# Casting expert weights one expert ahead on ScalarE, and splitting the input loads over two queues, in an attention and expert-layer kernel

## The chip, the cores and the metric

The kernel runs on one core of one Trainium2 chip. The metric is the device time of one execution in microseconds (us). Three runs of the kernel before the change gave a median of 178.97 us (178.81 to 179.06).

## What is computed

All data is fp32. `x` and `ctx` have the shape (8, 128, 256): 8 batch entries, 128 rows, 256 positions. There are 16 heads of 8 rows each. The reference, cut to what matters:

```python
kv  = einsum('bhil,bhjl->bijhl', ctx, ctx)              # 8x8 products per head and position
y   = irfft(rfft(kv, 512) * rfft(ssm_kernel, 512))[..., :256] + kv * D
x   = x + einsum('bijhl,bhil->bjhl', y, layernorm(x))   # causal convolution, then the query
z   = layernorm(x)                                      # 1024 tokens of 256
top2 of softmax(z @ Wr)                                 # 8 experts, weights renormalised
out = x + sum_i w_i * ((silu(z @ Wg[i]) * (z @ Wu[i])) @ Wd[i])
```

## The kernel before the change

The program is written engine by engine: each engine has its own list of instructions in a fixed order, and semaphores join them. A wait therefore also holds everything behind it in the same list.

**First stage (heads).** The causal convolution of a head is a product with a Toeplitz matrix. ScalarE writes the reversed filter into `kpad`, VectorE adds the skip weight to it (line 630), and a DMA from ScalarE's queue puts it into device memory (line 451); SyncE then loads one Toeplitz tile `toep` for each head, four in flight (lines 336 and 342). Inputs are loaded as 16 tiles of 128 KB on SyncE's queue, x and ctx alternating in four groups of two (line 333). For each group of four heads TensorE transposes ctx and the queries (`transpose_c`, `transpose_q`), and ScalarE evacuates them into the rings `kx` and `qx` (`evacuate_k`, `evacuate_q`; the latter also writes `qT`). The queries are the normalised x with positions reversed; VectorE makes all eight tiles (`query`, line 623).

For each head h there is a chain over four engines. GpSimd multiplies pairs of ctx rows into `kv` (`products`, line 298; VectorE does it for head 0); it may start once the convolution of head h-4 is done. ScalarE copies a part of it for wrap-around (`wrap`, line 305). TensorE does the convolution into one of two PSUM buffers (`convolve`, lines 924 to 926); it needs the product, the wrap, the Toeplitz tile, and VectorE to be done with the buffer two heads earlier. VectorE multiplies by the query out of PSUM (`weighted`, line 667) and reduces (`summed`, line 586).

VectorE's list is `beside(h)`, `weighted(h)`, `summed(h-1)` for h from 0 to 15. `beside` holds side work: at h = 6, 10 and 14 it makes the routing logits and the choice of two experts for one group (`group_logits`, `group_members`, `add_x`), among others the two-input operations that write `chosen` (line 696) and `member` (line 699), one waiting for the other. At h = 13 it adds a constant to a variance (`var`, line 599), and at h = 14 it refines the reciprocal root (`reciprocal_root`, lines 604 to 608). `add_x(g)` frees a PSUM bank for which TensorE's `begin(g+1)` waits.

**Expert weights.** Weights of each of the 8 experts are split in two parts for products of nearly fp32 accuracy: ScalarE casts the raw weights into `w_hi` (`split_hi`, line 480), GpSimd subtracts to get `w_lo` (`split_lo`, line 400). SyncE loads the raw weights into three buffers, so expert e+3 is loaded after the split of expert e. GpSimd's list has the splits of experts 0 to 5 behind the products of heads 5, 7, 9, 11, 13 and 15, and those of experts 6 and 7 after them. ScalarE's list puts each cast behind the wrap of the head whose product goes just ahead of that split:

```python
split_hi(0); wrap(6); evacuate_k(2); wrap(7); split_hi(1); evacuate_q(2); wrap(8, 9); split_hi(2); wrap(10)
```

**Between the stages** VectorE ends the second layernorm group by group (`variance`, `reciprocal_root`, `shifts`), counts the tokens of each expert and computes which rows go to which of 23 blocks. ScalarE normalises, and rows go to device memory.

**Second stage (blocks).** GpSimd gathers 128 rows for each block, TensorE multiplies with the split weights, and GpSimd scatters the results (lines 417 to 435); the last step adds both choices to x.

At the start GpSimd's list has 13 instructions that fill constants used only from head 6 on (lines 375 to 394), and TensorE runs a loop of 12 matmuls without use to keep its clock (`keep_clock`, line 878), then a small product for the router (`wr_ps`) that VectorE copies (line 635).

Of the kernel before, what the change touches and what calls it, by code (L numbers as in the profile page):

```python
# [28 lines left out]
ALU = mybir.AluOpType  # L29
# [3 lines left out]
P = 128  # L33
# [3 lines left out]
def xattn_moe_kernel(nc, x, ctx, ssm, skip, w_route, w_gate, w_up, w_down, out):  # L37
# [5 lines left out]
    K = 2  # L43
# [22 lines left out]
    CLOCK0, CLOCK1, CLOCK2 = 12, 6, 4  # L66
# [16 lines left out]
    with ExitStack() as stack:  # L83
# [159 lines left out]
        s_xn = sem("s_xn")  # L243
        s_xnd = [sem(f"s_xnd{i}") for i in range(NG)]
# [84 lines left out]
        def _(sp):  # L329
            for g in range(NG):  # L330
                for sems, dst, src in ((s_x, X, x), (s_ctx, C, ctx)):
                    for n in (2 * g, 2 * g + 1):
                        sp.dma_start(dst[:, n, :], tile_rows(src, n)).then_inc(sems[g], 16)  # L333
            sp.wait_ge(s_kpd, 16)
            for h in range(4):
                sp.dma_start(toep[:, h, :], toeplitz[:, h, :]).then_inc(s_toep[h], 16)
            for e in range(RAWS):
                load_raw(sp, slice(e, e + 1), RAW[e])
            load_after = {9: 3, 11: 4, 13: 5, 15: 6}
            for h in range(4, H):  # L340
                sp.wait_ge(s_conv, h - 3)
                sp.dma_start(toep[:, h % 4, :], toeplitz[:, h, :]).then_inc(s_toep[h % 4], 16)
# [21 lines left out]
        def _(pool):  # L364
# [10 lines left out]
            nc.gpsimd.memset(member[:], 0.0).then_inc(s_const, 1)  # L375

            def iota(dst, pattern, base=0, rows=0):
                nc.gpsimd.iota(dst, pattern, base=base, channel_multiplier=rows,
                               allow_small_or_imprecise_dtypes=True).then_inc(s_const, 1)

            iota(iota_e[:], [[0, B], [1, E]])
            iota(iota_b[:], [[1, NBLK]])
            iota(tri[:], [[1, E], [-1, E]])
            iota(full[:], [[0, E], [P, T // P]])
            iota(iota_rb[:], [[-1, P]])
            iota(iota_bp[:], [[P, NBLK]])
            iota(part[:], [[0, 1]], rows=1)
            iota(tile_at[:], [[0, K], [P, B], [0, NBLK]])
            iota(spare[:], [[P, NBLK]], base=K * T, rows=1)
            pool.wait_ge(s_const, 12)  # L390
            nc.gpsimd.affine_select(out=before[:], in_=ones[:], compare_op=ALU.is_gt, fill=0.0, base=0,
                                    pattern=[[1, P]], channel_multiplier=-1).then_inc(s_const, 1)
            nc.gpsimd.tensor_scalar(tri[:], tri[:], 0.0, None, ALU.is_gt).then_inc(s_const, 1)
            nc.gpsimd.tensor_scalar(iota_bp[:], iota_bp[:], SNAP, None, ALU.add).then_inc(s_const, 1)
# [9 lines left out]
            for h in range(1, H):  # L404
                if h >= 4:
                    pool.wait_ge(s_conv, h - 3)
# [33 lines left out]
        def _(act):  # L440
# [45 lines left out]

            take_root(0)
            evacuate_k(0)
            evacuate_q(0)
            evacuate_k(1)  # L490
            wrap(1)
            take_root(1)
            wrap(2, 3)
            evacuate_q(1)
            wrap(4, 5)
            split_hi(0)
            wrap(6)
            evacuate_k(2)
            wrap(7)
            split_hi(1)  # L500
            evacuate_q(2)
            wrap(8, 9)
            split_hi(2)
# [3 lines left out]
            split_hi(3)  # L507
            evacuate_q(3)
            wrap(12, 13)
            split_hi(4)  # L510
# [3 lines left out]
            split_hi(5)  # L514
            normalise(0, slice(0, 4))
            split_hi(6)
            take_root(3)
            normalise(1, PAIR[2])
            split_hi(7)
# [45 lines left out]
        def _(dve):  # L565
# [61 lines left out]
            dve.wait_ge(s_x[0], 2 * 16)  # L627
            first = statistics(PAIR[0])
            dve.wait_ge(s_flt, 2 * 16)
            tt(kpad[:, L - 1:L], flt[:, 0:1], skip_sb[:], ALU.add).then_inc(s_kpa, 1)  # L630
            settle(first)
            settle(aggregate(PAIR[0], 0))
            variance(PAIR[0], 0)
            dve.wait_ge(s_route, 1)
            nc.vector.tensor_copy(wr_c, wr_ps).then_inc(s_wrc, 1)
            for n in reciprocal_root(PAIR[0], 0, 0):
                settle(n)
# [12 lines left out]
            for n in reciprocal_root(slice(2, B), 0, 1):  # L650
                settle(n)
# [448 lines left out]
```

## Time and profile before

| What | Value |
|---|---|
| Median of three runs | 178.97 us |
| The profiled execution | 178.55 us |
| Its span, first to last instruction | 176.8 us |
| Mean granted TensorE clock, share of full speed | 0.878 |
| Busy: TensorE, VectorE, ScalarE, GpSimd | 126.2, 112.3, 68.3, 95.9 us |

PE is TensorE, PEld its weight load, DVE VectorE, ACT ScalarE, POOL GpSimd and SP SyncE; a q behind the name is the engine's own issuing of DMAs. A row of the timeline gives the start in us from the start of the span, the duration, the engine, the line, the operation, the tile that is written and those that are read, and in brackets the idle time before it with what ended it. A row of instruction groups gives the count, then busy us in all and the mean in ns, then the idle time ahead of them. Where an engine stands still inside an instruction, that counts as the instruction's duration.

### The profile page before, as it was taken

What the parts mean: (1) busy time and instruction counts of PE and PEld (TensorE: products, weight loads), DVE (VectorE), ACT (ScalarE), POOL (GpSimd) and SP (SyncE); (2) the same over time, 40 slices, a digit from 0 to 9 for tenths busy, and PEclk for the clock granted to TensorE, in tenths of its full rate; (3) what the DMA queues carried; (4) which work ended last, traced back from release to release, by engine and by line L of the source; (5) the groups of instructions that cost most, each with busy time, mean ns of one, the idle gap of its engine ahead of it and who ended that gap; (6) DMA issues with size and microseconds to landing.
All of it is one profiled execution on the core that took longest, in us unless ns stands there. A gap on an engine that the chain in (4) does not pass through costs nothing.

```text
span 176.8 us, 2671 instructions
## 1 busy us (share of the span) xinstructions
PE 126.2 (71%) x654; PEld 89.1 (50%) x655; DVE 112.3 (63%) x296; ACT 68.3 (39%) x160; POOL 95.9 (54%) x93
## 2 busy tenths in 40 slices
PE   4926999997994976040039899999999999990000
PEld 1413656563453643040024488888888888870000
DVE  0376798994799699998998454453544444430353
ACT  4071043544091341436080244645564555551000
POOL 8280506685959677061704765777777774444000
PEclk9996999996999999655556999999999999999555
DMA  3769951456175241031010331423333343012795
GB/s 96 213 191 202 365 160 36 94 189 190 34 217 141 85 133 49 0 119 39 22 59 22 98 94 58 118 90 108 103 110 97 89 109 98 36 53 89 207 324 181
DMA packets 18136, 20.86 MB, mean 118 GB/s; under 512 B 2288, under 2 KB 16656, under 8 KB 18128
## 3 DMA queue, kind: packets, MB, share of 16 engines
q1 hardware_dynamic: 14976, 14.16, 27.4%
q0 software_dynamic: 2208, 6.03, 11.4%
q10 hardware_dynamic: 944, 0.57, 1.1%
q8 instruction: 4, 0.07, 0.2%
q14 instruction: 4, 0.03, 0.0%
HBM read 15.62 MB, written 5.14 MB: 117 GB/s over the span
## 4 chain that ended last, share of the span: by engine, by line
PE 56%; DVE 21%; DMA 8%; SPq 6%; issue 6%; POOL 1%; ACT 0%; POOLq 0%
PE Z L924 6%; PE x_banks L1029 6%; PE x_banks L1031 6%; PE x_banks L1030 6%; PE Z L925 6%; PE Z L926 5%; SPq L333 4%; DVE oT L586 4%; DVE var L599 4%; DMA oT<-choice_rows 3%; PE Z L1029 3%; PE Z L1031 3%; PE Z L1064 3%; PE Z L1030 3%; PE x_banks L1043 3%
## 5 line engine op out<-in xcount | busy, mean ns | idle before, releaser
L400 POOL TENSOR_TENSOR w_lo<-w_raw,w_hi 128x1536 fp32r<-128x1536 f32 x8 | 27.5, 3444 | 25.6 <-ACT w_hi L480 25.6
L417 POOL DMA_INDIRECT terms<-xn_rows,src_tok x23 | 22.9, 994 | 14.2 <-DVE src_tok L586 7.5
L435 POOL DMA_INDIRECT choice_rows<-terms,dst_row x23 | 22.7, 986 | 14.4 <-ACT terms L555 9.6
L583 DVE TENSOR_TENSOR terms<-Z,qx 128x640 f32<-128x640 f32 (+1 forms) x32 | 20.5, 687 | 7.8 <-PE Z L926 7.6
L298 POOL TENSOR_TENSOR kv<-kx 128x640 f32<-128x640 f32 x15 | 18.6, 1259 | 10.5 <-PE Z L926 6.3
L924 PE MATMUL Z<-kv,toep 128*128 128x440 f32 x32 | 16.3, 592 | 8.7 <-issue 4.9
L583 DVE TENSOR_TENSOR C<-x_banks,C 128x256 f32<-128x256 f32 x23 | 9.8, 424 | 18.9 <-ACT C L541 18.9
L1029 PE MATMUL x_banks<-w_hi,xh 128*128 x46 | 20.0, 434 | 0.0
L586 DVE TENSOR_REDUCE oT<-terms 128x128 f32<-128x1024 f32 x16 | 19.3, 1207 | 0.0
L583 DVE TENSOR_TENSOR xl<-x_banks,xh 128x256 fp32r<-128x256 f32 x23 | 9.8, 424 | 13.5 <-ACT xh L535 13.5
L1031 PE MATMUL x_banks<-w_hi,xl 128*128 x46 | 18.2, 396 | 0.0
L1030 PE MATMUL x_banks<-w_lo,xh 128*128 x46 | 18.1, 395 | 0.0
L541 ACT ACTIVATE C<-x_banks 128x256 f32<-128x256 f32 x23 | 8.9, 385 | 19.1 <-PE x_banks L1031 19.1
L925 PE MATMUL Z<-kv,toep 128*128 128x440 f32 x32 | 15.8, 579 | 0.0
L926 PE MATMUL Z<-kv,toep 128*128 128x440 f32 x32 | 15.0, 553 | 0.0
L1029 PE MATMUL Z<-w_hi,hh 128*128 x46 | 14.9, 325 | 0.1
L305 ACT COPY kv<-kv 128x240 f32<-128x240 f32 x15 | 5.9, 408 | 23.3 <-POOL kv L298 23.2
L555 ACT ACTIVATE terms<-Z,w_slot 128x256 f32<-128x256 f32 x23 | 10.9, 476 | 8.8 <-PE Z L1031 8.8
L1030 PE MATMUL Z<-w_lo,hh 128*128 x46 | 13.0, 282 | 0.0
L1031 PE MATMUL Z<-w_hi,hl 128*128 x46 | 13.0, 282 | 0.0
L947 PE MATMUL x_banks<-fw,oT 128*128 128x136 f32 x32 | 5.6, 328 | 9.0 <-DVE oT L586 8.7
L480 ACT CAST w_hi<-w_raw 128x1536 fp32r<-128x1536 f32 x8 | 11.8, 1469 | 0.0
(140 smaller groups left out, 250.4 us busy)
## 6 DMA issues: line engine op xcount, KB each, us to landing
toep<-kpad SPq DMA_DIRECT2D x16, 128.0 KB, 3.1
w_raw<-in_L_ffn_Wg SPq DMA_DIRECT2D x8, 256.0 KB, 4.1
w_raw<-in_L_ffn_Wu SPq DMA_DIRECT2D x8, 256.0 KB, 4.3
w_raw<-in_L_ffn_Wd SPq DMA_DIRECT2D x8, 256.0 KB, 4.8
X<-in_x SPq DMA_DIRECT2D x8, 128.0 KB, 2.8
C<-in_ctx SPq DMA_DIRECT2D x8, 128.0 KB, 2.8
xn_rows<-Q SPq DMA_DIRECT2D x4, 256.0 KB, 2.1
C<-choice_rows SPq DMA_DIRECT2D x4, 256.0 KB, 4.4
```

Source lines behind the costliest of these rows:

```text
L298: return engine.tensor_tensor(pairs.rearrange("p m (j d) -> p m j d", d=ND), kx[:, r, :, hl, 0:G].unsqueeze(3).to_broadcast([P, LT * B, G, ...
L400: nc.gpsimd.tensor_tensor(w_lo[:, e, :], w_raw[:, s, :], w_hi_f[:, e, :], ALU.subtract).then_inc(s_lo, 1)
L417: pool.indirect_dma_start(rows[:, k % 4, :], None, xn_d, bass.IndirectOffsetOnAxis(ap=src_tok[:, k:k + 1], axis=0)).then_inc(s_gath[k % 4] ...
L435: pool.indirect_dma_start(y_d, bass.IndirectOffsetOnAxis(ap=dst_row[:, n:n + 1], axis=0), ys[:, n % 4, :], None).then_inc(s_scat[n % 4], 16)
L583: return nc.vector.tensor_tensor(dst, a, b, op)
L586: return nc.vector.tensor_reduce(dst, a, AX, op)
L924: nc.tensor.matmul(y[:, 0], near, early, start=True, stop=True)
L925: nc.tensor.matmul(y[:, 1], near, late, start=True, stop=False)
L926: nc.tensor.matmul(y[:, 1], far, early, start=False, stop=True).then_inc(s_conv, 1)
L1029: nc.tensor.matmul(dst, a_hi, b_hi, start=t == 0, stop=False)
L1030: nc.tensor.matmul(dst, a_hi, b_lo, start=False, stop=False)
L1031: last = nc.tensor.matmul(dst, a_lo, b_hi, start=False, stop=t == tiles - 1)
```

## The change

SyncE loads only the first two groups of x, and all of ctx; the first two Toeplitz tiles go ahead of the third group of ctx, the next two and the first raw weights ahead of the fourth. The third and fourth group of x are loaded from GpSimd's queue at the start, and GpSimd's 13 constant-filling instructions move to just before the product of head 4. ScalarE makes the query tiles 2 to 7 in place of VectorE, and every cast from the second on moves ahead by about one expert in its list. VectorE starts with the filter's skip weight, does head 0's product ahead of the first query, and moves the reciprocal root of tiles 2 to 7 to head 1. TensorE does 6 instead of 12 idle matmuls, transposes ctx ahead of the router's small product, and waits for its copy later. SyncE loads the raw weights one head earlier. The diff, cut (the moved constant fills stand for themselves by their first and last):

```diff
...
     SNAP = 1.5 * 2 ** 30
-    CLOCK0, CLOCK1, CLOCK2 = 12, 6, 4
+    CLOCK0, CLOCK1, CLOCK2 = 6, 6, 4
     assert HD == P and G == 8 and LT == 2 and FT == 2 and B == 8 and E == 8 and NBLK == 23
...
         s_xn = sem("s_xn")
+        s_qshift = sem("s_qshift")
+        s_qa = sem("s_qa")
         s_xnd = [sem(f"s_xnd{i}") for i in range(NG)]
...
         def _(sp):
-            for g in range(NG):
-                for sems, dst, src in ((s_x, X, x), (s_ctx, C, ctx)):
-                    for n in (2 * g, 2 * g + 1):
-                        sp.dma_start(dst[:, n, :], tile_rows(src, n)).then_inc(sems[g], 16)
+            def load_tiles(dst, src, sems, g):
+                for n in (2 * g, 2 * g + 1):
+                    sp.dma_start(dst[:, n, :], tile_rows(src, n)).then_inc(sems[g], 16)
+
+            def load_toep(h):
+                sp.dma_start(toep[:, h % 4, :], toeplitz[:, h, :]).then_inc(s_toep[h % 4], 16)
+
+            for g in (0, 1):
+                load_tiles(X, x, s_x, g)
+                load_tiles(C, ctx, s_ctx, g)
             sp.wait_ge(s_kpd, 16)
-            for h in range(4):
-                sp.dma_start(toep[:, h, :], toeplitz[:, h, :]).then_inc(s_toep[h], 16)
-            for e in range(RAWS):
+            load_toep(0)
+            load_toep(1)
+            load_tiles(C, ctx, s_ctx, 2)
+            load_toep(2)
+            load_toep(3)
+            load_raw(sp, slice(0, 1), RAW[0])
+            load_tiles(C, ctx, s_ctx, 3)
+            for e in range(1, RAWS):
                 load_raw(sp, slice(e, e + 1), RAW[e])
-            load_after = {9: 3, 11: 4, 13: 5, 15: 6}
+            load_after = {8: 3, 10: 4, 12: 5, 14: 6}
             for h in range(4, H):
                 sp.wait_ge(s_conv, h - 3)
-                sp.dma_start(toep[:, h % 4, :], toeplitz[:, h, :]).then_inc(s_toep[h % 4], 16)
+                load_toep(h)
                 if h in load_after:
...
             nc.gpsimd.memset(minus_mean[:], -1.0 / L).then_inc(s_const, 1)
-            nc.gpsimd.memset(member[:], 0.0).then_inc(s_const, 1)
-
...
-
-            iota(iota_e[:], [[0, B], [1, E]])
...
-            iota(spare[:], [[P, NBLK]], base=K * T, rows=1)
-            pool.wait_ge(s_const, 12)
...
-            nc.gpsimd.tensor_scalar(iota_bp[:], iota_bp[:], SNAP, None, ALU.add).then_inc(s_const, 1)
+            for g in (2, 3):
+                for n in (2 * g, 2 * g + 1):
+                    pool.dma_start(X[:, n, :], tile_rows(x, n)).then_inc(s_x[g], 16)
...
             for h in range(1, H):
+                if h == 4:
+                    nc.gpsimd.memset(member[:], 0.0).then_inc(s_const, 1)
+
+                    def iota(dst, pattern, base=0, rows=0):
+                        nc.gpsimd.iota(dst, pattern, base=base, channel_multiplier=rows,
+                                       allow_small_or_imprecise_dtypes=True).then_inc(s_const, 1)
+
+                    iota(iota_e[:], [[0, B], [1, E]])
...
+                    iota(spare[:], [[P, NBLK]], base=K * T, rows=1)
+                    pool.wait_ge(s_const, 12)
+                    nc.gpsimd.affine_select(out=before[:], in_=ones[:], compare_op=ALU.is_gt, fill=0.0, base=0,
+                                            pattern=[[1, P]], channel_multiplier=-1).then_inc(s_const, 1)
+                    nc.gpsimd.tensor_scalar(tri[:], tri[:], 0.0, None, ALU.is_gt).then_inc(s_const, 1)
+                    nc.gpsimd.tensor_scalar(iota_bp[:], iota_bp[:], SNAP, None, ALU.add).then_inc(s_const, 1)
+
...
+            def query(tiles):
+                act.wait_ge(s_qshift, 1)
+                for b in range(tiles.start, tiles.stop):
+                    q, from_x = (a[:, b, :].rearrange("p (t l) -> p t l", t=LT) for a in (Q, X))
+                    nc.scalar.activation(q[:, :, ::-1], from_x, ACT.Identity, bias=shift[:, b:b + 1],
+                                         scale=rstd[0][:, b:b + 1]).then_inc(s_qa, 1)
+
...
             evacuate_q(0)
+            wrap(1)
             evacuate_k(1)
-            wrap(1)
             take_root(1)
             wrap(2, 3)
+            query(PAIR[1])
+            wrap(4)
+            query(PAIR[2])
+            wrap(5)
             evacuate_q(1)
-            wrap(4, 5)
             split_hi(0)
+            split_hi(1)
             wrap(6)
...
             wrap(7)
-            split_hi(1)
+            query(PAIR[3])
             evacuate_q(2)
+            split_hi(2)
             wrap(8, 9)
-            split_hi(2)
+            split_hi(3)
             wrap(10)
...
             wrap(11)
-            split_hi(3)
             evacuate_q(3)
+            split_hi(4)
             wrap(12, 13)
-            split_hi(4)
+            split_hi(5)
             wrap(14)
...
             wrap(15)
-            split_hi(5)
+            split_hi(6)
             normalise(0, slice(0, 4))
-            split_hi(6)
+            split_hi(7)
             take_root(3)
             normalise(1, PAIR[2])
-            split_hi(7)
             take_root(4)
...
             nc.vector.memset(warm[:], 1.0).then_inc(s_warm, 1)
-            dve.wait_ge(s_x[0], 2 * 16)
-            first = statistics(PAIR[0])
             dve.wait_ge(s_flt, 2 * 16)
             tt(kpad[:, L - 1:L], flt[:, 0:1], skip_sb[:], ALU.add).then_inc(s_kpa, 1)
-            settle(first)
+            dve.wait_ge(s_x[0], 2 * 16)
+            settle(statistics(PAIR[0]))
             settle(aggregate(PAIR[0], 0))
             variance(PAIR[0], 0)
+            for n in reciprocal_root(PAIR[0], 0, 0):
+                settle(n)
+            dve.wait_ge(s_kT, 1)
+            step(products(nc.vector, 0, 0))
+            wrap_products(nc.vector.tensor_copy, 0).then_inc(s_kv0, 1)
+            query(PAIR[0])
             dve.wait_ge(s_route, 1)
             nc.vector.tensor_copy(wr_c, wr_ps).then_inc(s_wrc, 1)
-            for n in reciprocal_root(PAIR[0], 0, 0):
-                settle(n)
-            query(PAIR[0])
             for g in range(1, NG):
...
                 n = statistics(PAIR[g])
-            dve.wait_ge(s_kT, 1)
-            first = mark(products(nc.vector, 0, 0))
-            settle(n)
-            n = aggregate(slice(2, B), 0)
-            settle(first)
-            wrap_products(nc.vector.tensor_copy, 0).then_inc(s_kv0, 1)
-            settle(n)
+            settle(n)
+            settle(aggregate(slice(2, B), 0))
             variance(slice(2, B), 0)
-            for n in reciprocal_root(slice(2, B), 0, 1):
-                settle(n)
-            step(tt(std[:], var[0][:], rstd[0][:], ALU.mult))
-            query(PAIR[1])
...
                 if h == 1:
+                    for n in reciprocal_root(slice(2, B), 0, 1):
+                        settle(n)
+                    nc.vector.scalar_tensor_tensor(shift[:, 2:B], mv[0][:, 2:B, 0], -1.0, rstd[0][:, 2:B], ALU.mult,
+                                                   ALU.mult).then_inc(s_qshift, 1)
+                    step(tt(std[:], var[0][:], rstd[0][:], ALU.mult))
+                if h == 2:
                     nc.vector.tensor_copy(fw[:, E:CW], flip).then_inc(s_fw, 1)
-                    query(PAIR[2])
-                if h == 2:
-                    query(PAIR[3])
                 if h == 3:
...
-            pe.wait_ge(s_const, 2)
-            pe.wait_ge(s_wr, 16)
-            pe.wait_ge(s_ident, 4)
-            nc.tensor.matmul(wr_ps, flip, wr_sb[:], start=True, stop=False)
-            for t in range(LT):
-                last = nc.tensor.matmul(wr_ps, minus_mean[:], wr_sb[:, t:t + 1, :].to_broadcast([P, LT, E]),
-                                        start=False, stop=t == LT - 1)
-            last.then_inc(s_route, 1)
             def transpose_tiles(src, g, bank):
...
             def transpose_q(g):
-                pe.wait_ge(s_q, 2 * g + 2)
                 if g:
+                    pe.wait_ge(s_qa, 2 * g)
                     pe.wait_ge(s_qT, g)
+                else:
+                    pe.wait_ge(s_q, 2)
                 transpose_tiles(Q, g, TB[:, 1, :]).then_inc(s_qtr, 1)
...
+            pe.wait_ge(s_ident, 4)
             transpose_c(0)
-            pe.wait_ge(s_wrc, 1)
+            pe.wait_ge(s_const, 2)
+            pe.wait_ge(s_wr, 16)
+            pe.wait_ge(s_ident, 4)
+            nc.tensor.matmul(wr_ps, flip, wr_sb[:], start=True, stop=False)
+            for t in range(LT):
+                last = nc.tensor.matmul(wr_ps, minus_mean[:], wr_sb[:, t:t + 1, :].to_broadcast([P, LT, E]),
+                                        start=False, stop=t == LT - 1)
+            last.then_inc(s_route, 1)
             transpose_q(0)
...
             convolve(0, 1)
+            pe.wait_ge(s_wrc, 1)
             begin(0)
...
```

## Rows read from the trace of the kernel before

**Rows 1.** Stretches: length, busy PE, PEld, DVE, ACT, POOL; clock, DMA share, GB/s.

```profile
18.63:36.36 17.73, 17.39 (x67) 10.11 (x66) 16.52 (x34) 7.13 (x14) 8.92 (x6) 1.00 0.55 164
36.36:51.89 15.53, 13.85 (x50) 7.95 (x49) 11.95 (x27) 6.62 (x13) 11.77 (x7) 0.89 0.49 138
51.89:70.73 18.84, 13.70 (x60) 8.25 (x58) 17.12 (x38) 5.35 (x10) 14.63 (x7) 1.00 0.37 110
70.73:94.88 24.15, 6.15 (x53) 4.51 (x54) 22.98 (x75) 10.45 (x17) 6.85 (x3) 0.53 0.13 44
```

**Rows 2.** Waits of POOL, 8 to 92 us: total, times, longest.

```profile
POOL w_lo L400 <- ACT w_hi L480: 25.6, 8, 6.5
```

**Rows 3.** Timeline of all engines, 2 to 16 us.

```profile
2.28 0.15 POOL L375 MEMSET member<- 128x72 bf16 x1
...
2.32 5.23 PE L878 MATMUL Z<-ones 128*128 128x512 bf16 x12 [2.32 <-POOL ones L373]
...
5.10 0.33 ACTq L451 DMA_DIRECT2D kpad<-oT  x1
...
5.13 0.29 POOL L394 TENSOR_SCALAR iota_bp<-iota_bp 128x23 f32<-128x23 f32 x1
...
7.97 0.64 PE L893 MATMUL x_banks<-ident,C 128*128 128x128 f32 x4
...
8.65 0.59 ACT L313 COPY kx<-x_banks 128x512 f32<-128x512 f32 x1 [2.96 <-PE x_banks L893]
...
9.59 3.72 POOL L298 TENSOR_TENSOR kv<-kx 128x640 f32<-128x640 f32 x3 [4.17 <-ACT kx L314]
...
11.19 2.02 SPq L336 DMA_DIRECT2D toep<-kpad  x4
...
13.01 0.98 DVE L298 TENSOR_TENSOR kv<-kx 128x640 f32<-128x640 f32 x1
...
14.72 1.80 PE L924 MATMUL Z<-kv,toep 128*128 128x440 f32 x2 [3.74 <-DVE kv L305]
```

**Rows 4.** Groups of instructions, whole span.

```profile
L417 POOL DMA_INDIRECT terms<-xn_rows,src_tok x23 | 22.9, 994 | 14.2 <-DVE src_tok L586 7.5 <-issue 3.7 <-PE x_banks L1043 3.0
...
L475 ACT ACTIVATE Q<-X,shift,rstd 128x256 f32<-128x256 f32 x8 | 4.3, 591 | 8.8 <-DVE shift L612 8.8
...
L623 DVE TENSOR_SCALAR Q<-X,mv,rstd 128x256 f32<-128x256 f32 x8 | 2.9, 407 | 0.1
```

**Rows 5.** DMA issues: count, size, median us to landing.

```profile
toep<-kpad SPq DMA_DIRECT2D x16, 128.0 KB, 3.1
...
C<-in_ctx SPq DMA_DIRECT2D x8, 128.0 KB, 2.8
...
kpad<-oT ACTq DMA_DIRECT2D x1, 24.0 KB, 2.5
```

**Rows 6.** Timeline around the first choice of experts, 35 to 36 us.

```profile
35.44 0.19 DVE L583 TENSOR_TENSOR chosen<-iota_e,top_e 128x32 f32<-128x32 f32 x1
...
35.67 0.17 DVE L583 TENSOR_TENSOR member<-chosen 128x16 bf16<-128x16 f32 x1
...
35.83 3.47 POOL L400 TENSOR_TENSOR w_lo<-w_raw,w_hi 128x1536 fp32r<-128x1536 f32 x1 [1.88 <-ACT w_hi L480]
```

**Rows 7.** Timeline of POOL and DVE, 59 to 88 us.

```profile
59.11 3.44 POOL L400 TENSOR_TENSOR w_lo<-w_raw,w_hi 128x1536 fp32r<-128x1536 f32 x1 [1.88 <-ACT w_hi L480]
...
61.37 1.21 DVE L599 TENSOR_SCALAR var<-mv 128x4 f32<-128x4 f32 x1
...
62.52 2.46 POOL L298 TENSOR_TENSOR kv<-kx 128x640 f32<-128x640 f32 x2
...
66.86 3.42 POOL L400 TENSOR_TENSOR w_lo<-w_raw,w_hi 128x1536 fp32r<-128x1536 f32 x1 [1.88 <-ACT w_hi L480]
...
67.10 3.20 DVE L583 TENSOR_TENSOR newton<-rstd 128x4 f32<-128x4 f32 x1
...
84.55 2.88 DVE L599 TENSOR_SCALAR var<-mv 128x2 f32<-128x2 f32 x1
```

More of the change, by code:

```diff
@@ L374, in _ @@
             nc.gpsimd.memset(minus_mean[:], -1.0 / L).then_inc(s_const, 1)
-            nc.gpsimd.memset(member[:], 0.0).then_inc(s_const, 1)
-            def iota(dst, pattern, base=0, rows=0):
-                nc.gpsimd.iota(dst, pattern, base=base, channel_multiplier=rows,
-                               allow_small_or_imprecise_dtypes=True).then_inc(s_const, 1)
-            iota(iota_e[:], [[0, B], [1, E]])
[L382 to L388, printed above, removed]
-            iota(spare[:], [[P, NBLK]], base=K * T, rows=1)
-            pool.wait_ge(s_const, 12)
-            nc.gpsimd.affine_select(out=before[:], in_=ones[:], compare_op=ALU.is_gt, fill=0.0, base=0,
-                                    pattern=[[1, P]], channel_multiplier=-1).then_inc(s_const, 1)
-            nc.gpsimd.tensor_scalar(tri[:], tri[:], 0.0, None, ALU.is_gt).then_inc(s_const, 1)
-            nc.gpsimd.tensor_scalar(iota_bp[:], iota_bp[:], SNAP, None, ALU.add).then_inc(s_const, 1)
+            for g in (2, 3):
+                for n in (2 * g, 2 * g + 1):
+                    pool.dma_start(X[:, n, :], tile_rows(x, n)).then_inc(s_x[g], 16)
             w_hi_f = w_hi[:].bitcast(F32)
@@ L404, in _ @@
             for h in range(1, H):
+                if h == 4:
[4 more added lines that the diff above has]
+                    iota(iota_e[:], [[0, B], [1, E]])
+                    iota(iota_b[:], [[1, NBLK]])
+                    iota(tri[:], [[1, E], [-1, E]])
+                    iota(full[:], [[0, E], [P, T // P]])
+                    iota(iota_rb[:], [[-1, P]])
+                    iota(iota_bp[:], [[P, NBLK]])
+                    iota(part[:], [[0, 1]], rows=1)
+                    iota(tile_at[:], [[0, K], [P, B], [0, NBLK]])
+                    iota(spare[:], [[P, NBLK]], base=K * T, rows=1)
[4 more added lines that the diff above has]
+                    nc.gpsimd.tensor_scalar(iota_bp[:], iota_bp[:], SNAP, None, ALU.add).then_inc(s_const, 1)
                 if h >= 4:
```

## The prediction, made before the result was known

> **What bounds the kernel now.** I read the page's chain of waits first, then the stretches between four marks on VectorE, then the waits of GpSimd, then single timelines. The marks are the starts of VectorE's query multiplication for heads 0, 6, 10 and 14, at 18.63, 36.36, 51.89 and 70.73 us; 94.88 is the first gather. In the first stretch TensorE is busy 17.39 of 17.73 us: heads 0 to 5 are bound by TensorE [rows 1]. From 36.36 to 70.73 neither TensorE (27.6 of 34.4) nor VectorE (29.1) is full [rows 1]; GpSimd is what paces them: it waits 25.6 us in all for ScalarE's casts, 1.88 each time the split stands between two products [rows 2, 7]. From 70.73 on VectorE is busy 22.98 of 24.15 us, a serial chain [rows 1].
>
> But VectorE's busy time is not all work. An operation on 128x4 numbers took 3.20 us, begun at 67.10, while a split ran from 66.86 to 70.28; another took 1.21 and ended at 62.58, just as a split ended at 62.55; the one at 84.55 took 2.88 [rows 7]. So some VectorE operations that touch only SBUF stand still until GpSimd's running instruction ends. Head 0's product on VectorE (0.98, begun 13.01, while GpSimd's three products ran until 13.31) fits too [rows 3]. The first choice of experts escapes: `chosen` and `member` run from 35.44 to 35.84, in the 1.88 us in which GpSimd waits for its cast [rows 6]. The change closes just that gap. Like the operation at 67.10 (line 605, a product of one SBUF tile with itself), both have two SBUF inputs, so I take it that they will stand too. The Trainium skill ("SBUF — State Buffer", section "SBUF: two separate sides") calls this an exclusive lock, held for a whole instruction, for VectorE operations with two SBUF inputs or in a two-port mode; the trace agrees in the three operations above. By that rule the sum is the one below, and without it that of rival (a).
>
> **Term 1, the front: -3.7 us.** Sixteen loads take SyncE until 11.19, 0.65 each [rows 3]; with eight it is free at 6.0. The filter's DMA, now issued at 5.10, no longer waits for statistics: about 4.05, landed 2.5 later at 6.6 [rows 3, 5]. Toeplitz tile 0 goes out then and lands 3.1 later, at 9.7 [rows 5]. Six idle matmuls fewer (5.23 for twelve) free TensorE at 4.9 [rows 3]. The first ctx pair, issued by 2.8, lands at 5.6 [rows 5]; transposes 0.6 and evacuation 0.9 follow (8.65 to 9.59) [rows 3], so products start at 7.1 instead of 9.59. VectorE's product takes 0.7 (0.98 less the 0.3 in which it stood), its wrap copy then waits for one GpSimd product (3.72/3 = 1.24) and takes 0.2; two queries at 0.41 give 10.1 [rows 3, 4]; eight transposes, about 1.1 (0.64 for four, the second lot overlapped), give 11.2 for the first convolution, against 14.72 [rows 3]. That convolution took 3.9 (14.72 to 18.63) after 3.74 idle [rows 1, 3]; the idle time ahead is shorter now, I take off 0.2. Head 0 reaches VectorE at 14.9. Bounds: if VectorE gets in only behind all three GpSimd products, 0.9 is left; if that convolution runs as fast as the groups behind it, some 5.
>
> What is moved beside it costs nothing under these covers. GpSimd's four loads have no row; the nearest of that queue, an indirect one of the same 128 KB, costs 0.99 each [rows 4], SyncE's 0.65: 2.6 to 4 us from 2.28 on, over by 6.3, ahead of its products at 7.1; uncovered they would cost the head chain nothing before head 1's convolution at 14.9. The constants, 3.1 us (2.28 to 5.42) [rows 3], now lie between products 3 and 4, where GpSimd waits for the first convolution (product 3 ends near 11.8); uncovered, up to 3.1 on head 4, which has as much to spare. Six queries on ScalarE cost 0.59 each [rows 4], 3.5 us in a stretch where it is busy 7.13 of 17.73 [rows 1]; they push the second query evacuation, and if they push it past TensorE's turn, up to 1 us is lost. VectorE saves 2.4 us of queries (6 x 0.407) [rows 4] and takes the reciprocal root into head 1, but TensorE bounds this stretch, so I enter 0 for heads 0 to 5.
>
> **Term 2, the first choice of experts: +2.8.** The second split started 35.83, 17.2 after head 0's mark; without its wait and with ScalarE's slightly earlier first cast it starts 14.9 to 15.3 after, and runs until about 18.5. `chosen` comes 16.8 after the mark (35.44 less 18.63) [rows 6]: it waits 1.7. When it ends, the product that stands in GpSimd's list goes first, and `member`, which waits for `chosen`, waits another 1.1 to 1.2. Bounds: 0, and 4.9 if a split and not a product comes between. Queued behind are the multiplication of head 6, `add_x`, and TensorE's `begin(1)`.
>
> **Term 3, heads 6 to 9: -2.1 or +1.4.** VectorE was busy 11.95 of 15.53 us [rows 1]; with products and casts ahead, 3.5 us of idle time go. GpSimd then needs 2 x 1.24 + 3.44 = 5.9 us for two heads, VectorE about 6.0 with the side work: both run without a pause, and the second choice meets GpSimd again. From the end of the second split GpSimd works off five products and two splits, about 13.2 us; VectorE comes to `chosen` of the second choice after 1.4 for the first choice's waits, 0.7, and 11.1 of the 11.95: also 13.2. So it falls on the seam of two products. Just before it only `member` waits, behind a product: 1.4. Just behind it `chosen` waits for a product and `member` for a split: 4.9. I can't tell which, and take the middle, -0.35.
>
> **Term 4, heads 10 to 13: -2.4.** Of 18.84 us, 17.12 were busy [rows 1]: 1.7 of idle time go. The 3.0 us at 67.10 stay [rows 7]: the seventh cast stands behind a root and a wrap that VectorE's `var` releases, so that its split starts some 2.1 us after `var` and meets the same operation. The stall of `var` (1.0) [rows 7] becomes 0.6 or 0: -2.1 or -2.8.
>
> **Term 5, the tail: -2.7.** The eighth cast takes the list place of the seventh, so its split stalls the third group's variance as the seventh's did; nothing is left to stall the fourth's, 2.88 less about 0.15 [rows 7]. The eighth split ends ahead of that.
>
> The sum is -3.7 + 2.8 - 0.35 - 2.4 - 2.7 = -6.4 (rounded): with the two branches -7.8 and -5.0. The profiled execution took 178.55 (span 176.8), 0.42 under the median of 178.97, so the forecast is 172.6 beside that median. From 94.88 on nothing changes.
>
> **Rivals.** (a) *`chosen` and `member` don't stand still.* For it: no row shows these two waiting. Against: the operation at 67.10 also has two SBUF inputs. Then term 2 is 0 and term 3 is -3.5: 166.9. (b) *The front gains little*, because GpSimd's products go ahead of VectorE's or tiles from GpSimd's queue land late; VectorE reads them ahead of head 0. For it: no load of this kind is in the trace, and product 0 now starts together with GpSimd's. Term 1 is then about -0.7: 175.6, and up to 178.9. (c) *GpSimd keeps the port through its unbroken list*, so that `chosen` waits until GpSimd itself has to wait, which is at product 12, for a convolution that needs head 6. Its place is the first choice, and it decides as soon as a waiting VectorE operation isn't served between two GpSimd instructions. Price: two splits and four products more (11.7), 13.2 late in place of 2.8; term 1 falls to -0.9, terms 3 to 5 give -8.4 as no split is left to meet: +3.9, so 182.9, slower. Against it: at 62.58 VectorE was served although a product stood queued and started at 62.52 [rows 7]. (d) *The casts don't come ahead*, because raw weights land late or a cast holds up a wrap; then the gap at the choices stays open, terms 2 to 4 are 0 and the time is 172.6 as well: only GpSimd's wait would tell.
>
> **Chances.** Forecast 0.60, (a) 0.13, (b) 0.14, (c) 0.08, (d) 0.05. The range of 167 to 177 takes in both branches with the front's bounds, all of (d), most of (b) and the upper half of (a). About 0.2% is what a measurement of this kernel can tell from no change; faster by more: (a), (d), the forecast and most of (b) with a share kept back for what I don't see, 0.86; within it 0.03; slower 0.11, which is (c) and the end of (b).
>
> **What would show it.** GpSimd's wait on casts falls from 25.6 to under 8 us; the first convolution starts near 11.2 and head 0's multiplication near 14.9; `chosen` or `member` of the first choice lasts over 1 us; the longest `newton` stays near 3; only one `var` of the tail lasts over 2. Wrong: `chosen` at 0.19 everywhere (a), a first convolution behind 13.5 (b), a `chosen` of over 5 us (c).

## The result, and the profile after

The changed kernel takes 177.35 us (median of 20 runs, 176.13 to 184.17), the kernel before 179.25 (20 runs beside them): ratio 0.988, 95% interval 0.985 to 0.991. It is faster by 1.2%, some 2.2 us, where 6.4 were forecast. Four of the 20 executions of the changed kernel (up to 184.17 us) and three of the kernel before (up to 181.47) are over 1.5% above the fastest of their kernel; the ratios here leave such executions out, medians don't.

The profiled execution took 177.63 us, its span 175.6. It is 0.92 us below the profiled execution before (178.55), so the two profiles account for about half of the 2.2 us. The stretches between the same five marks as before (VectorE's start of heads 0, 6, 10 and 14, and the first gather), in the columns of [rows 1]:

```profile
0.00:19.23 19.23, 10.82 (x31) 6.58 (x33) 9.49 (x30) 6.21 (x16) 11.21 (x31) 1.00 0.77 231
19.23:39.10 19.87, 18.84 (x70) 10.57 (x68) 18.22 (x36) 12.84 (x24) 13.55 (x8) 1.00 0.45 120
39.10:55.40 16.30, 12.25 (x48) 6.97 (x48) 16.13 (x28) 8.39 (x14) 16.30 (x9) 1.00 0.54 169
55.40:72.35 16.95, 16.73 (x50) 10.21 (x51) 13.13 (x37) 2.27 (x4) 8.71 (x4) 0.70 0.18 57
72.35:93.75 21.40, 6.40 (x61) 4.71 (x60) 20.23 (x75) 9.10 (x16) 3.44 (x2) 0.60 0.15 50
```

Against [rows 1], the front is 0.60 us longer (18.63 to 19.23), then come +2.14, +0.77, -1.89 and -2.75: in sum -1.13, nearly the whole difference of the spans (1.2). All of the gain comes from the last two stretches. In the third GpSimd is now busy all the time (16.30 of 16.30) and VectorE almost (16.13), yet it is longer than before: part of that busy time is standing.

The front, on the timeline of all engines:

```profile
6.43 1.09 PE L910 MATMUL x_banks<-ident,C 128*128 128x128 f32 x4 [1.35 <-DMA C<-in_ctx]
...
8.50 4.29 POOL L300 TENSOR_TENSOR kv<-kx 128x640 f32<-128x640 f32 x3 [3.80 <-ACT kx L316]
8.53 1.91 DVE L300 TENSOR_TENSOR kv<-kx 128x640 f32<-128x640 f32 x1 [2.27 <-ACT kx L316]
...
10.47 1.22 DVE L307 COPY kv<-kv 128x240 f32<-128x240 f32 x1
...
11.61 1.69 DVE L652 TENSOR_SCALAR Q<-X,mv,rstd 128x256 f32<-128x256 f32 x2
...
13.35 1.12 PE L910 MATMUL x_banks<-ident,Q 128*128 128x128 f32 x4 [4.74 <-DVE Q L652]
...
15.11 1.68 PE L943 MATMUL Z<-kv,toep 128*128 128x440 f32 x2
```

VectorE's product, its copy and its two queries last 1.91, 1.22 and 1.69 us. The product ends at 10.44, the copy at 11.69 and the first query at 12.95, each about one GpSimd product (1.25) after the last: the engines take turns, and each time one of GpSimd's three products goes first. Before, VectorE's product lasted 0.98 [rows 3]. The first convolution starts at 15.11 instead of 14.72.

The first two choices of experts, on the timeline of GpSimd and VectorE, where before `chosen` and `member` lasted 0.19 and 0.17 us [rows 6]:

```profile
33.89 3.45 POOL L396 TENSOR_TENSOR w_lo<-w_raw,w_hi 128x1536 fp32r<-128x1536 f32 x1
...
36.03 1.35 DVE L612 TENSOR_TENSOR chosen<-iota_e,top_e 128x32 f32<-128x32 f32 x1
...
37.30 2.46 POOL L300 TENSOR_TENSOR kv<-kx 128x640 f32<-128x640 f32 x2
37.42 1.16 DVE L612 TENSOR_TENSOR member<-chosen 128x16 bf16<-128x16 f32 x1
...
50.20 1.30 DVE L612 TENSOR_TENSOR chosen<-iota_e,top_e 128x32 f32<-128x32 f32 x1
...
51.41 3.44 POOL L396 TENSOR_TENSOR w_lo<-w_raw,w_hi 128x1536 fp32r<-128x1536 f32 x1
...
51.54 3.34 DVE L612 TENSOR_TENSOR member<-chosen 128x16 bf16<-128x16 f32 x1
```

At 36.03 `chosen` waits for the rest of a split, `member` for the product behind it: 2.2 us lost. At 50.20 `chosen` waits for a product, `member` for a whole split: 4.3 us lost. What follows, and the tail:

```profile
55.62 1.44 PE L956 MATMUL x_banks<-fw,Q 128*128 128x8 f32 x8 [3.06 <-DVE X L612]
...
64.63 1.67 PE L944 MATMUL Z<-kv,toep 128*128 128x440 f32 x2
...
67.14 1.29 DVE L612 TENSOR_TENSOR terms<-Z,qx 128x640 f32<-128x640 f32 x2 [2.95 <-PE Z L945]
...
78.99 2.85 DVE L628 TENSOR_SCALAR var<-mv 128x2 f32<-128x2 f32 x1
...
86.18 0.17 DVE L628 TENSOR_SCALAR var<-mv 128x2 f32<-128x2 f32 x1
```

TensorE stood 3.06 us for the `add_x` behind that choice and was then at half its clock (granted 0.50, which is 1.2 of 2.4 GHz, from 58 to 66 us). VectorE later waited 2.95 us for head 13's convolution, which ran in that time (1.67 us for two of its products). In the tail the third group's `var` stands for 2.85 us, as it did before (2.85); the last `var` takes 0.17 us where it stood 2.88 before [rows 7].

### The profile page after: what moved, and what is told of

Its sections match the earlier page's. It is cut to its first block, busy times and chain, and to the rows that moved or that the text cites. A ratio compares the mean times of both kernels' runs of the same rounds, so it can differ in the third digit from the quotient of the medians.

```text
span 175.6 us, 2651 instructions
## 1 busy us (share of the span) xinstructions
PE 129.1 (74%) x648; PEld 91.9 (52%) x649; DVE 113.0 (64%) x291; ACT 71.1 (41%) x166; POOL 98.7 (56%) x97
## 4 chain that ended last, share of the span: by engine, by line
PE 56%; DVE 25%; DMA 6%; issue 6%; SPq 2%; ACT 1%; POOL 1%; POOLq 0%; DVEq 0%
PE x_banks L1057 6%; PE x_banks L1058 6%; PE x_banks L1059 6%; DVE oT L615 5%; PE Z L943 5%; PE Z L944 5%; PE Z L945 4%; DVE terms L612 4%; PE Z L1057 3%; DMA oT<-choice_rows 3%; DVE X L612 3%; PE Z L1059 3%; PE Z L1058 3%; PE Z L1092 3%; PE x_banks L1071 3%
## 5 line engine op out<-in xcount | busy, mean ns | idle before, releaser
L396 POOL TENSOR_TENSOR w_lo<-w_raw,w_hi 128x1536 fp32r<-128x1536 f32 x8 | 27.6, 3448 | 19.6 <-ACT w_hi L498 19.6
L300 POOL TENSOR_TENSOR kv<-kx 128x640 f32<-128x640 f32 x15 | 19.1, 1292 | 8.1 <-PE Z L945 4.3
L943 PE MATMUL Z<-kv,toep 128*128 128x440 f32 x32 | 17.2, 623 | 0.0
L944 PE MATMUL Z<-kv,toep 128*128 128x440 f32 x32 | 16.8, 609 | 0.0
L945 PE MATMUL Z<-kv,toep 128*128 128x440 f32 x32 | 15.5, 569 | 0.0
```

The source lines that it names most:

```text
L300: return engine.tensor_tensor(pairs.rearrange("p m (j d) -> p m j d", d=ND), kx[:, r, :, hl, 0:G].unsqueeze(3).to_broadcast([P, LT * B, G, ...
L396: nc.gpsimd.tensor_tensor(w_lo[:, e, :], w_raw[:, s, :], w_hi_f[:, e, :], ALU.subtract).then_inc(s_lo, 1)
L943: nc.tensor.matmul(y[:, 0], near, early, start=True, stop=True)
L944: nc.tensor.matmul(y[:, 1], near, late, start=True, stop=False)
L945: nc.tensor.matmul(y[:, 1], far, early, start=False, stop=True).then_inc(s_conv, 1)
```

## The experiments

Eleven kernels ran, one of them twice, each in five rounds beside the kernel before on the same chip. Ratios are to the kernel before; the changed kernel's is 0.988. Durations of single operations are from one profiled execution of each kernel.

**Is it the port in the front?** GpSimd's products wait for the two queries:

```diff
             pool.wait_ge(s_kT, 1)
+            pool.wait_ge(s_q, 2)
             for h in range(1, H):
```

> The changed kernel, with one wait more: GpSimd starts its products only when VectorE has written the first two query tiles. Theory (the port shared by VectorE and GpSimd costs the front about 3 us): head 0's product, its wrap copy and the two queries on VectorE last 0.7, 0.25 and 0.8 us instead of 1.91, 1.22 and 1.69; the first convolution starts near 12.1 instead of 15.1 us and VectorE's head 0 multiplication near 16.2 instead of 19.2; the time is 2 to 3 us below the changed kernel's, 174.5 to 175.5, unless the later choices of experts meet other instructions of GpSimd. Rival (the front is set by the late landing of ctx and by TensorE's clock): the three durations fall, but the first convolution stays behind 14 us and the time within 0.7 us of the changed kernel's.

Measured: 175.0 us, ratio 0.970 (0.963 to 0.977). The timeline of VectorE and TensorE:

```profile
8.72 0.83 DVE L300 TENSOR_TENSOR kv<-kx 128x640 f32<-128x640 f32 x1 [2.25 <-ACT kx L316]
9.58 0.28 DVE L307 COPY kv<-kv 128x240 f32<-128x240 f32 x1
9.78 0.73 DVE L653 TENSOR_SCALAR Q<-X,mv,rstd 128x256 f32<-128x256 f32 x2
...
12.33 1.54 PE L944 MATMUL Z<-kv,toep 128*128 128x440 f32 x2
...
15.39 1.29 DVE L613 TENSOR_TENSOR terms<-Z,qx 128x640 f32<-128x640 f32 x2 [0.92 <-PE Z L946]
```

The three operations take 1.8 us instead of 4.8, the first convolution starts at 12.33 instead of 15.11, and head 0 reaches VectorE at 15.39 instead of 19.23. The theory holds and its rival falls. Of these 3.84 us the waits give 2.78, up to the start of the first convolution. The other 1.06 is a shorter first convolution, 3.06 us instead of 4.12, and that is not shown to come of the edit: in four kernels of this document with the same front (the changed kernel, late choices, casts back, and both together) it takes between 3.02 and 4.12 us.

**And the rest of the front?** First the idle matmuls (`CLOCK0` 6 back to 12), then GpSimd's loads of x held until ctx has landed:

```diff
-    CLOCK0, CLOCK1, CLOCK2 = 6, 6, 4
+    CLOCK0, CLOCK1, CLOCK2 = 12, 6, 4
```

> The changed kernel with twelve idle matmuls at the start again instead of six. Theory (the front's loss is the shared port, not the clock): ctx transposes wait for TensorE until 7.6 us and then last about 0.65 instead of 1.09 us, head 0 reaches VectorE at 19 to 20 us as in the changed kernel (19.2), and the time stays within 0.7 us of it. Rival (the shorter idle loop costs the front its clock): query transposes and the first convolution get faster by more than the 0.7 us lost, head 0 reaches VectorE at 18.2 us or earlier, and the time falls by 1 us or more.

```diff
+            pool.wait_ge(s_ctx[0], 2 * 16)
             for g in (2, 3):
```

> The changed kernel, with GpSimd's four loads of x held until the first pair of ctx has landed. Theory (those loads run beside the first ctx pair, which therefore landed at 6.4 us instead of 5.6): TensorE starts its ctx transposes at 5.6 to 5.9 us, head 0 reaches VectorE 0.5 to 0.8 us earlier, at 18.4 to 18.7, and the time falls by 0 to 1 us. Rival (the ctx pair is late for another reason): the transposes start at 6.4 again and the time stays.

Measured with twelve matmuls: median 176.72 us, ratio 0.983 (0.976 to 0.989), not to be told from the changed kernel's. In the profile head 0 starts at 18.51, 0.7 earlier than in the changed kernel, between theory and rival: the first convolution starts 0.31 later (15.42) and is 3.1 instead of 4.1 us long. As that length varies as much without the edit, the 0.7 us is not shown to come of the matmuls. The ctx transposes, straight behind the idle matmuls, last 0.63 us instead of 1.09:

```profile
7.20 0.63 PE L910 MATMUL x_banks<-ident,C 128*128 128x128 f32 x4
```

With the loads held, the median is 181.22 us and the ratio 0.992 (0.986 to 0.997), not to be told from the changed kernel's either. The timeline, then that of GpSimd alone:

```profile
5.49 0.63 PE L911 MATMUL x_banks<-ident,C 128*128 128x128 f32 x4 [0.40 <-DMA C<-in_ctx]
...
7.12 5.35 DVE L300 TENSOR_TENSOR kv<-kx 128x640 f32<-128x640 f32 x1 [0.71 <-ACT kx L316]
```

```profile
5.66 2.42 POOL L391 DMA_DIRECT2D X<-in_x  x4 [3.33 <-DMA C<-in_ctx]
8.02 3.76 POOL L300 TENSOR_TENSOR kv<-kx 128x640 f32<-128x640 f32 x3
```

ctx does land earlier, 5.49 instead of 6.43, so GpSimd's loads did delay it. The Trainium skill says that DMAs of all issuing engines run on the same 16 DMA engines, and that issuing from several saves only issue time ("DMA: Bandwidth & Descriptors", section "Issuing engines are not separate DMA queues"); these 0.94 us agree. But the gain is lost at once: VectorE's product, asked for while GpSimd issues those loads, stands 5.35 us over the loads and all three products, and head 0 reaches VectorE at 20.02, not at the 18.4 to 18.7 of the theory. (The transposes last 0.63 us here too, with six idle matmuls but a pause of 0.40 us ahead of them instead of 1.35.)

**Are the choices in the way?** The first two groups' choices move to head 14; `add_x` stays:

```diff
                     settle(group_logits(h // HG - 1))
-                    group_members(h // HG - 1)
+                    if h == 14:
+                        for g in range(3):
+                            group_members(g)
                     add_x(h // HG - 1)
```

> The changed kernel with the choice of two experts of the first two groups (max_index, chosen, member) moved from heads 6 and 10 to head 14, beside that of the third group. Theory (chosen and member stand still behind GpSimd's products and splits, 2.2 us at head 6 and 4.2 us at head 10, and TensorE's clock falls in the pause that follows): head 6 starts 18 us behind head 0 instead of 19.9, no row of chosen or member lasts over 0.4 us unless a split runs at head 14, the convolutions of heads 12 and 13 are at the full clock, and the time falls by 2.5 to 6 us, to 171.5 to 175. Rival (VectorE's stalls there are covered, since GpSimd or TensorE sets the pace): the time falls by less than 1 us.

Measured: 174.11 us, ratio 0.967 (0.962 to 0.973). Head 6 starts 17.0 us behind head 0 (19.9 in the changed kernel) and head 10 29.1 (36.2). The gain came, though at head 14 `chosen` now stood 3.42 us: 7.1 us won by head 10, part given back. The convolutions of heads 12 and 13 ran at the full clock (granted 1.00 from 56 to 62 us):

```profile
59.09 0.90 PE L947 MATMUL Z<-kv,toep 128*128 128x440 f32 x2
...
60.86 3.42 DVE L612 TENSOR_TENSOR chosen<-iota_e,top_e 128x32 f32<-128x32 f32 x1
```

**What are the casts ahead worth?** Put back, alone and with the choices late; and put ahead in the kernel before, twice:

```diff
             split_hi(0)
-            split_hi(1)
             wrap(6)
...
             wrap(7)
+            split_hi(1)
...
```

> The changed kernel with ScalarE's casts of experts 1 to 5 put back behind the wraps where the kernel before has them; the last two stay ahead. Theory (in the loop the gap that GpSimd's wait for the cast leaves lets chosen and member through, so the casts gain nothing there, and what they gain is in the tail): GpSimd waits 1.9 us for each of four casts again, chosen and member last 0.19 and 0.17 us at heads 6 and 10, and the time is 176 to 177.5, equal to or up to 1.3 us below the changed kernel's. Rival (the casts ahead are what makes the changed kernel faster, 1.9 us for each): the time rises by 4 us or more, to over 181.

> The changed kernel with the choices of the first two groups moved to head 14 and ScalarE's casts of experts 1 to 5 put back behind the wraps where the kernel before has them. No choice of experts stands in the loop then, so this prices the casts ahead by themselves. Theory (without those stalls GpSimd paces heads 6 to 13, and its waits of 1.9 us show): the time rises by 2 to 5 us over that of the kernel with the late choices alone, to 176 to 179 us. Rival (VectorE's own work of 6 to 7.5 us for two heads covers GpSimd's waits): within 1 us of it, 173.5 to 175.

> The kernel before with the casts one expert ahead and the raw weights one head earlier, and nothing else of the change. Theory (GpSimd's wait is traded for VectorE's at the choices of experts; only the tail's stall of 2.7 us goes): chosen or member stand still for 2 us at head 6 and for 1 to 4.5 us at head 10; the time falls by 1 to 3.5 us against the kernel before, 175.5 to 178. Rival (GpSimd paces the loop and its 1.9 us waits were worth their full length): the time falls by 8 us or more, to 171 or less. Second rival (without the front of the change it loses): slower than the kernel before by over 0.4 us.

> The kernel before with the casts one expert ahead and nothing else, once more, for a second profile, since the first profiled execution (183.54 us) lay 6.7 us over the median of 176.86. Theory (a choice that finds GpSimd's list unbroken is sometimes served at the next seam and sometimes only where the list breaks): the median is 176 to 178 again, and chosen and member of the second choice together stand for 1 to 5 us in an execution near that median, not for 10.5. Rival (VectorE is never served in an unbroken list): chosen lasts about 10 us again, in an execution near the median.

Casts back: 181.58 us, ratio 1.008 (1.004 to 1.012) against 0.988, so 3.6 us more. My theory fell. GpSimd waits its 1.88 us again, but the gap it leaves is not where the choice comes:

```profile
35.69 3.43 POOL L396 TENSOR_TENSOR w_lo<-w_raw,w_hi 128x1536 fp32r<-128x1536 f32 x1 [1.88 <-ACT w_hi L498]
...
35.92 3.25 DVE L612 TENSOR_TENSOR chosen<-iota_e,top_e 128x32 f32<-128x32 f32 x1
```

`chosen` comes 0.23 us behind the split's start; before the change it came 0.39 ahead of it [rows 6]. That the choices passed there was a matter of fractions of a us, not a property of the late casts. The rival's number nearly came out (over 181 us, though 3.6 us and not 4), but its cause (1.9 us for each cast) doesn't show: heads 6 to 9 take 15.5 us, less than the changed kernel's 16.3, and what is lost lies ahead of head 6 (1.9 us, with stalls of 3.25 and 1.16) and in heads 10 to 13 (1.9 us, with `chosen` at 3.42). With the choices late, casts back cost more still: 180.53 us, ratio 1.006 (1.002 to 1.009) against 0.967, some 7 us. Of that heads 6 to 9 take 2.9 us, where no choice stands (15.0 us against 12.1: GpSimd's pace, the rival's cause), and heads 10 to 13 take 5.2. Some 3 of these come from the choices at head 14, where two operations now meet two splits in a row; with late choices alone one stood there, for 3.42:

```profile
66.24 6.80 POOL L396 TENSOR_TENSOR w_lo<-w_raw,w_hi 128x1536 fp32r<-128x1536 f32 x2 [1.88 <-ACT w_hi L498]
...
66.32 3.39 DVE L612 TENSOR_TENSOR member<-chosen 128x16 bf16<-128x16 f32 x1
...
70.03 3.07 DVE L612 TENSOR_TENSOR chosen<-iota_e,top_e 128x32 f32<-128x32 f32 x1
```

In the kernel before, the casts ahead alone give 176.86 us, ratio 0.982 (0.976 to 0.988), and the second time 177.99, 0.991 (0.987 to 0.995). The second profile (178.01 us) has `chosen` and `member` at 1.96 and 1.16 us, then 1.28 and 3.34, the same branch as in the changed kernel. The first is of an execution of 183.54 us; in it the `chosen` of the second choice stood 10.48 us, through two products, a split, two products and a split, until GpSimd's list had to wait:

```profile
51.38 10.48 DVE L583 TENSOR_TENSOR chosen<-iota_e,top_e 128x32 f32<-128x32 f32 x1
```

```profile
58.39 3.42 POOL L400 TENSOR_TENSOR w_lo<-w_raw,w_hi 128x1536 fp32r<-128x1536 f32 x1
```

By the ratios the casts alone give what the whole change gives, and the changes to the front together add nothing that these intervals can tell.

**Together, and what is left.** Held products with late choices; then the choices behind head 15's sum (and TensorE's use of them later) and the eighth cast ahead of the first normalisation; then that with twelve idle matmuls; then, instead, the variance at head 12:

> Both edits that gained: GpSimd's first products held until the two query tiles of VectorE are written, and the choices of the first two groups moved to head 14. Theory (the front's and the loop's stalls behind GpSimd are independent of each other): the gains of the two add up, about 3 and 4 us on the changed kernel, so 170 to 172.5 us where the kernel before is at 180, and VectorE's head 0 starts near 15.4. Rival (what one edit saves stands again elsewhere, since VectorE then meets other instructions of GpSimd): 173 us or more.

```diff
             split_hi(6)
-            normalise(0, slice(0, 4))
             split_hi(7)
+            normalise(0, slice(0, 4))
...
             variance(PAIR[2], 1)
+            for g in range(3):
+                group_members(g)
```

> The kernel with both gaining edits (products held, choices at head 14), with the choices of the first three groups moved on to behind head 15's sum, where TensorE adds the last group's attention, the ranks made in one go behind the fourth, and the eighth cast ahead of the first normalisation. Theory (what is left are stalls behind splits: chosen at head 14, 2 us, and the variance behind the eighth split, 2.7 us): the eighth split ends ahead of head 15's sum, no chosen and no variance of the tail lasts over 0.4 us, and the time is 167.5 to 170 us where the kernel with the two edits has 171.2. Rival (the three choices, some 2.6 us of VectorE's time, are now on its chain in the tail and the eighth split stalls newton at head 14 instead): 170.5 us or more.

> The same with twelve idle matmuls at the start instead of six. Theory (as in the changed kernel, where twelve brought head 0 forward by 0.7 us, by a first convolution that is sooner at full rate): 0.3 to 1 us less than with six. Rival (with the products held the front's end is set by the ctx transposes, which twelve delay): the same time or up to 0.5 us more.

```diff
                     pending[0] = aggregate(slice(0, 4), 1)
-                if h == 13:
                     settle(pending[0])
                     variance(slice(0, 4), 1)
```

> The kernel with both gaining edits (products held, choices at head 14), with VectorE's variance of the first four tiles moved from head 13 to head 12, right behind their statistics. In that kernel the variance was asked for at 53.50 us, 0.8 of the way through a product, and stood for 4.93 us over the next product and a split, until GpSimd's list broke. Theory (it is the moment of the request that decides; one from the middle of a split is served at that split's end): asked for near 51.4 us, inside the fifth split, it lasts 1 to 1.5 us, head 13's multiplication starts 2.5 to 4 us earlier, and the time falls by 1.5 to 3.5 us, to 168 to 170. Rival (this operation is never served while GpSimd's list is unbroken): it lasts 6 us or more, and the time rises by 1 us or more, to 172.3 or above.

Held and late: 171.24 us, ratio 0.948 (0.942 to 0.955); the gains add up. Choices behind the sum: 172.51, 0.960 (0.955 to 0.966), the rival: the tail is free of stalls, but `newton` at head 14 now stands behind splits (two operations, 1.64 and 3.34 us). With twelve matmuls 170.53, 0.951 (0.946 to 0.955): less, as the theory said, but by more than its 0.3 to 1 us. Head 0 starts at 16.11 against 17.00; with six matmuls and the same front it starts at 15.39, 15.91 and 16.02 in the other three kernels, so this does not show what the twelve are worth. None of these beats held and late. There one stall is worth a look, and the last kernel moved it (held and late first, then with the variance at head 12):

```profile
52.51 2.51 POOL L300 TENSOR_TENSOR kv<-kx 128x640 f32<-128x640 f32 x2
53.50 4.93 DVE L629 TENSOR_SCALAR var<-mv 128x4 f32<-128x4 f32 x1
54.93 3.48 POOL L396 TENSOR_TENSOR w_lo<-w_raw,w_hi 128x1536 fp32r<-128x1536 f32 x1
```

```profile
49.25 3.48 POOL L396 TENSOR_TENSOR w_lo<-w_raw,w_hi 128x1536 fp32r<-128x1536 f32 x1
...
51.49 1.27 DVE L629 TENSOR_SCALAR var<-mv 128x4 f32<-128x4 f32 x1
...
55.07 6.88 POOL L396 TENSOR_TENSOR w_lo<-w_raw,w_hi 128x1536 fp32r<-128x1536 f32 x2
...
58.48 3.52 DVE L613 TENSOR_TENSOR chosen<-iota_e,top_e 128x32 f32<-128x32 f32 x1
```

At 53.50 `var` was passed over at two ends of a GpSimd instruction (about 53.7 and 54.9) and served at the third. Asked for at 51.49, within a split, it was served at that split's end, 52.7: 1.27 us, as the theory said. Head 13 started 3.35 us earlier, but `chosen` at head 14 then stood 3.52 instead of 2.05 and head 14 came only 1.9 earlier. The time is 170.8 us, ratio 0.949 (0.943 to 0.956): no difference that can be measured, where the theory had a fall of 1.5 to 3.5 us.

## Why the prediction was right or wrong

The direction was right and the size wrong: 177.35 us against a forecast of 172.6 and a range up to 177.0.

**Term 1 failed, by 4.3 us.** It said -3.7 and is +0.6. Its steps, as forecast and as the profile has them:

| Step | Forecast, us | Measured, us |
|---|---|---|
| Start of GpSimd's and VectorE's products | 7.1 | 8.50 |
| VectorE's product, copy and two queries | 3.0 | 4.8 |
| Transposes, until the first convolution starts | 1.1 | 1.8 |
| First convolution, until VectorE takes head 0 | 3.7 | 4.1 |

The step that failed most is the second: "VectorE's product takes 0.7 [...], its wrap copy then waits for one GpSimd product (3.72/3 = 1.24) and takes 0.2; two queries at 0.41". It let VectorE go first and counted one wait. In fact product, copy and first query each stood behind a GpSimd product, which cost 1.8 us over the forecast. Holding GpSimd back took all three waits away and brought the first convolution 2.78 us forward, which shows the cause. Rival (b) came true, by the mechanism it names first, with a price for term 1 (-0.7) that was still 1.3 us too favourable. The row of VectorE's product, 0.98 us beside GpSimd's products [rows 3], was read as proof of the stall, and the step was then priced in the favourable order.

The other 2.5 us are smaller misses. ctx landed at 6.4 instead of 5.6, beside GpSimd's loads, as the kernel that holds them shows. The transposes took 1.09 us for four where 0.6 was taken; the granted clock reads 1.00 there, and what made them longer was not settled. The length of the first convolution varies between kernels with the same front by more than it was off.

**Term 2** was +2.8 and is +2.14: `chosen` stood for the rest of a split, `member` for the product behind it, as described.

**Term 3** was given as -2.1 or +1.4, and is +0.77: the dearer branch, with `chosen` behind a product and `member` behind a split. `chosen` came at 50.20, at the seam of two products (the one from 48.98 ended near 50.2), as the prediction had worked out. Entering the middle, -0.35, cost 1.1 us.

**Term 4** was -2.4 and is -1.89, but not as described: that the numbers are near is luck. `newton` didn't stand (the seventh split ended at 69.62, ahead of it), nor did `var`. Instead TensorE, after its pause at the second choice, was at half its clock, and VectorE waited 2.95 us for head 13's convolution; with the choices late there was neither that pause nor the fall. The prediction names TensorE's `begin(1)` behind the first choice, but term 4 puts nothing for the pause and the clock behind the second.

**Term 5** was -2.7 and is -2.75, by the mechanism named.

The sign by which the casts were to be known was wrong: GpSimd's wait for casts fell only from 25.6 to 19.6 us, not to under 8.

```profile
POOL w_lo L396 <- ACT w_hi L498: 19.6, 3, 8.8
```

The five waits of 1.9 us in the loop did go, so rival (d) is out. What is left is one wait ahead of the first split and two behind GpSimd's last product (5.32, 5.50 and 8.77 us). The kernel before had 16.2 us of that kind, and the forecast gave no reason for them to go. Rival (a) is refuted, as `chosen` and `member` do stand (its sum, 166.9, comes to 166.7 by its own terms). Rival (c), that GpSimd keeps the port through its list, did not decide the profiled execution of the changed kernel, but the stalls of 5.35, 4.93 and 10.48 us in the experiments are of its kind: my evidence against it, one operation served at the next end, was too thin for a rule.

The Trainium skill's exclusive lock ("SBUF — State Buffer", section "Who interferes with whom") holds here for two SBUF inputs (`chosen`, 1.35 us), for a plain copy (1.22) and for an operation with one tile and a constant (`var`, 1.27). The Trainium skill also says there that the order of issue decides who blocks. In the front GpSimd's products started at 8.50 and VectorE's at 8.53, and VectorE was the one that stood: that order is what I had wrong. Some stalls, of 4.93 and 5.35 us, outlasted the one instruction.

## What to carry to other kernels

When VectorE and GpSimd both work out of SBUF, closing an idle gap of one engine may move the stalls of the other: list the operations of VectorE that meet GpSimd, and ask for each what GpSimd runs at that moment. Leaving the gap open is no protection, as here the choices met a split with the late casts too. Where a moved operation starts together with GpSimd's work, price both orders, and keep the order yourself by a wait: here one wait was worth some 3 us. Side work that nothing needs yet, like the choices of experts, can go out of the stretch in which both engines are full: here that was worth some 3.8 us (0.967 against 0.988), though part of the stalls came back at head 14.

## What the runs showed of the hardware

A VectorE operation that stands behind GpSimd is mostly served at the end of GpSimd's running instruction, but not always. `var`, asked for 0.99 us into a product, stood 4.93 us over two more instructions; in the two kernels with the choices behind head 15's sum it did so again (4.80 and 4.91 us). A product asked for during GpSimd's issuing of loads stood 5.35 us over three further instructions, and one `chosen` 10.48 us. In these rows the operations passed over were asked for late in a GpSimd instruction, or during loads; what decides was not settled. GpSimd's issuing of four plain 128 KB loads took 2.41 us in all, 0.6 each. Four fp32 transposes lasted 1.09 us where TensorE had stood 1.35 us since its idle matmuls, and 0.63 where it had stood 0.40 us or not at all, with six as with twelve idle matmuls; the granted clock reads 1.00 in all three.
